# A gated network in pieces beside the value products of an attention stage

**Trace summary.** One profiled execution on the slowest core, in us unless ns is written; L12 is line 12 of the kernel. 1 busy time (PEld: TensorE's weight loads), 2 busy tenths in 40 slices (PEclk: granted clock), 3 DMA queues, 4 the chain that ended last, 5 costly groups with the idle time before them and its releaser, 6 DMA issues.

```text
span 989.6 us, 17011 instructions
## 1 busy us (share of the span) xinstructions
PE 856.6 (87%) x5944; PEld 572.4 (58%) x5944; DVE 664.9 (67%) x1574; ACT 429.3 (43%) x624; POOL 237.2 (24%) x279
## 2 busy tenths in 40 slices
PE   3789989898758989887898999979999989999997
PEld 2568787787736878764654554435444445444444
DVE  5653847657577574756267588857888877878961
ACT  3331322323033232222243466535666655666775
POOL 3751725525144242422121011100101000000010
PEclk9799999899869999999768799959999979989999
DMA  9000000000121121231212112211212112111000
GB/s 307 2 0 2 0 2 0 1 1 1 57 93 65 64 82 61 93 123 57 80 56 76 36 61 63 61 33 55 63 37 69 56 41 63 42 42 42 1 2 23
DMA packets 26241, 49.81 MB, mean 50 GB/s; under 512 B 3312, under 2 KB 12272, under 8 KB 25376
## 3 DMA queue, kind: packets, MB, share of 16 engines
q1 hardware_dynamic: 26160, 48.72, 15.6%
HBM read 33.77 MB, written 14.81 MB: 49 GB/s over the span
## 4 chain that ended last, share of the span: by engine, by line
PE 59%; DVE 20%; issue 9%; ACT 4%; DMA 2%; POOL 2%; SPq 0%; DVEq 0%; ACTq 0%; POOLq 0%
PE bank L768 15%; PE bank L728 14%; PE bank L436 11%; PE pairB L436 5%; PE pairA L436 5%; DVE mxp L1165 5%; PE pairB L748 3%; PE pairA L748 2%; DMA qs<-mT 1%; PE bank L777 1%; DVE tg L1028 1%; DVE hr L1033 1%; DVE stat L940 1%; DVE xn L949 1%; DVE hr L1151 1%
## 5 line engine op out<-in xcount | busy, mean ns | idle before, releaser
L1165 DVE TENSOR_REDUCE mxp<-bank 128x1 f32<-128x512 f32 x384 | 243.3, 683 | 36.2 <-PE bank L728 35.1
L728 PE MATMUL bank<-ks,qs 48*128 48x512 f32 (+3 forms) x640 | 236.0, 438 | 34.2 <-DVE mxp L1165 12.8
L915 ACT ACTIVATE pr<-pairA 128x1024 f32<-128x1024 f32 (+1 forms) x160 | 150.3, 939 | 156.8 <-PE pairA L748 155.9
L728 PEld LDWEIGHTS bank<-ks,qs 48*128 48x128 f32 x640 | 112.4, 200 | 146.5 <-issue 137.4
L768 PE MATMUL bank<-pr,vv 128*32 128x256 f32 (+1 forms) x2304 | 181.1, 402 | 0.0
L1304 POOL TENSOR_SCALAR_AFFINE_SELECT pr<-pr 128x256 f32<-128x256 f32 x128 | 51.6, 408 | 459.7 <-ACT pr L915 459.4
L915 ACT ACTIVATE pr<-pairB 128x1024 f32<-128x1024 f32 (+2 forms) x160 | 136.0, 850 | 24.2 <-PE pairB L748 18.6
L1170 DVE CUSTOM_DVE_ANT_0 junk<-bank,cmask 128x128 bf16<-128x128 f32 (+3 forms) x256 | 117.4, 485 | 31.3 <-PE bank L728 30.3
L748 PE MATMUL pairA<-qs,ks 49*128 49x512 f32 (+1 forms) x320 | 106.5, 461 | 7.4 <-DMA qs<-mT 7.2
L768 PEld LDWEIGHTS bank<-pr,vv 128*32 128x32 f32 x2304 | 69.3, 115 | 71.9 <-issue 35.3
L748 PE MATMUL pairB<-qs,ks 49*128 49x512 f32 (+2 forms) x320 | 86.4, 402 | 3.4 <-ACT pr L915 2.5
(11 more groups left out here) (150 smaller groups left out, 1155.0 us busy)
## 6 DMA issues: line engine op xcount, KB each, us to landing
ks<-scr_k SPq DMA_DIRECT2D x16, 392.0 KB
scr_q<-qks SPq DMA_DIRECT2D x24, 256.0 KB
scr_k<-qks SPq DMA_DIRECT2D x24, 256.0 KB
qs<-scr_q SPq DMA_DIRECT2D x64, 96.0 KB
ks<-scr_k SPq DMA_DIRECT2D x16, 294.0 KB
ks<-scr_k SPq DMA_DIRECT2D x16, 196.0 KB
out_y<-yo SPq DMA_DIRECT2D x16, 128.0 KB, 1.7
ks<-scr_k SPq DMA_DIRECT2D x16, 98.0 KB
```

Of the source, the lines that this page charges most:

```text
L728: pe.matmul(bank_of(step)[:, 0:w], qs[slot][rows, tiles(i)], k_stack(j, p)[rows, c * BLK:c * BLK + w], start=True, stop=True).then_inc(S[" ...
L915: act.activation(pr[:, g % 4, :, off:], gu[g % 2][:, :, off:], ACT.Exp, scale=QK_SCALE)\
L1165: dve.tensor_reduce(to, scores[:], AX_X, ALU.max).then_inc(S["mx_red"], 1)
```

**Timings so far.**

| | before |
|---|---|
| median of 3 | 989.78 us (988.46 to 1002.36) |
| profiled execution, its span | 991.33 us, 989.6 us |
| mean granted clock of TensorE | 0.922 |
| TensorE matmuls busy | 856.6 us (87%), 5944 instructions |
| VectorE busy | 664.9 us (67%) |
| ScalarE busy | 429.3 us (43%) |
| GpSimd busy | 237.2 us (24%) |
| chain that ended last | PE 59%, DVE 20%, issue 9%, ACT 4% |

**Task.**

```python
xn = _layernorm(x)
x = x + _L0_attn_ref(xn, ...) + _L0_ffn_ref(xn, ...)
xn = _layernorm(x)
x = x + _L1_attn_ref(xn, ...) + _L1_ffn_ref(xn, ...)

def _L1_ffn_ref(x, ...):              # the second gated network, inner width 704
    g = (xf @ gate_w.T) * gate_s
    u = (xf @ up_w.T) * up_s
    return ((silu(g) * u) @ down_w.T) * down_s
```

**Patch.** Token blocks 0 and 1 keep their second gated network in stage 2, spread over blocks 0, 1 and 2 (six, five and five steps). For token blocks 2 and 3 it is cut in 32 pieces: per block 6 gate products (`fg`), 6 up products (`fu`) and 4 down products (`dn`). Each takes one of the banks 1 to 3 in turn, and one stands before every second batch of value products, from the second batch on; a batch is two key tiles, and there are 160. The tanh, the two multiplications and the halving into high and low parts follow one to four users of those banks later. The full stop between the stages goes: its waits stand before the first use of the memory that they guard. The input of the network (`xT2`) and its weights live on into stage 3. The values get 17 columns per head instead of 32, so a value product writes 17 rows.

```diff
+FIRST_FFN = 2
+EVERY = 2
+RING = ("mx", "mt", "ct", "fa", "fb", "fg", "fu", "dn")
...
+    none = [()] * 6
+    filler = [[[s] for s in up0], [[s] for s in down0[:1]] + [[]] + [[s] for s in down0[1:] + up1[:3]],
+              [[s] for s in up1[3:4]] + [[]] + [[s] for s in up1[4:] + down1], none]
...
-        plan += [("f1", b, 0), ("q", b, 1), ("st", b, 0)] + nxt["qT'"]
-        plan += [("f1", b, 1), ("c", b)] + nxt["out"] + nxt["out'"]
-        plan += [("f1", b, 2), ("v", b, 0), ("f1", b, 3), ("k", b, 0)] + nxt["oT"] + [("f1", b, 4), ("k", b, 1)]
-        plan += [("st", b, 1)] + nxt["oT'"] + [("f1", b, 5)] + nxt["wo"] + nxt["wo'"] + [("v", b, 1)]
+        plan += fill[0] + [("q", b, 1), ("st", b, 0)] + nxt["qT'"]
+        plan += fill[1] + [("c", b)] + nxt["out"] + nxt["out'"]
+        plan += fill[2] + [("v", b, 0)] + fill[3] + [("k", b, 0)] + nxt["oT"] + [("k", b, 1)]
+        plan += [("st", b, 1)]
         if b == NB - 2:
             plan += [("ld", 0, p) for p in range(EARLY)]
-        plan += [("d1", b, 0)]
-        plan += nxt["xT"] + [("d1", b, 1)] + nxt["xT'"]
+        plan += nxt["oT'"] + fill[4] + nxt["wo"] + nxt["wo'"] + [("v", b, 1)]
+        plan += fill[5] + nxt["xT"] + nxt["xT'"]
...
+                plan.append(("at", batch))
...
-    return stage1_plan() + plan + [("into3",)] + loads[EARLY:] + first[1:] + plan3
+    return stage1_plan() + plan + first[:1] + weave(loads[EARLY:] + first[1:] + plan3)
+
+
+def weave(plan):
...
+    items = []
+    for b in range(FIRST_FFN, NB):
+        items += [(kind, b, m) for m in range(M1) for kind in ("fg", "fu")] + [()] + [("dn", b, i) for i in range(TPB)]
+    woven, users, due = [], 0, []
+
+    def flush(upto):
+        ready = [s for n, s in due if n <= upto]
+        due[:] = [(n, s) for n, s in due if n > upto]
+        woven.extend(ready)
+
+    def emit(s):
+        nonlocal users
+        if s[0] in RING:
+            flush(users)
+            users += 1
+        woven.append(s)
+
+    for s in plan:
+        if s[0] != "at":
+            emit(s)
+        elif items and s[1] % EVERY == 0:
+            s = items.pop(0)
+            if not s:
+                continue
+            if s[0] == "dn":
+                flush(users + 9)
+            emit(s)
+            if s[0] == "fg":
+                due += [(users + 1, ("ft", *s[1:])), (users + 2, ("fw", *s[1:]))]
+            elif s[0] == "fu":
+                due += [(users + 2, ("fr", *s[1:])), (users + 4, ("fh", *s[1:]))]
+            else:
+                due.append((users + 2, ("da", *s[1:])))
+    return woven
...
-        vv = sb("vv", [P, T // P, HEADS, 32], F32, s23)
+        vv = sb("vv", [P, T // P, HEADS, DH + 1], F32, s23)
...
-                        mm = pe.matmul(bank[0][32 * c:32 * c + 32, lo - hf * 2 * P:2 * P], vv[:, kt, 2 * p + e, :],
+                        mm = pe.matmul(bank[0][32 * c:32 * c + DH + 1, lo - hf * 2 * P:2 * P], vv[:, kt, 2 * p + e, :],
```

The products of a piece and what follows them on ScalarE and VectorE:

```diff
+                elif kind in ("fg", "fu"):
+                    _, b, m = step
+                    wait_bank(pe, step)
+                    w, done = (wg1, "gate_done") if kind == "fg" else (wu1, "up_done")
+                    product(pe, bank_of(step)[:], lambda a, k: w[:, a, k, tiles(m)], lambda a, k: xT2[:, b % 2, a, k, :], KD)\
+                        .then_inc(S[done], 1)
...
+                    act.activation(tg2[:, f % 2, :], bank_of(("fg", b, m))[:], ACT.Tanh, scale=gs1[:, m:m + 1])\
+                        .then_inc(S["tanh2_done"], 1)
...
+                    dve.scalar_tensor_tensor(tg2[:, f % 2, :], tg2[:, f % 2, :], 1.0, bank_of(("fg", b, m))[:],
+                                             ALU.add, ALU.mult).then_inc(S["w2_done"], 1)
...
+                    dve.scalar_tensor_tensor(hr2[:, f % 2, :], bank_of(("fu", b, m))[:], gus1[:, m:m + 1], tg2[:, f % 2, :],
+                                             ALU.mult, ALU.mult).then_inc(S["h2_raw"], 1)
```

More of the change, by code:

```diff
@@ L95 @@
 SIGNALS1 = {
-    "into2": [("ones_set", 1), ("vv_set", 2)], "into3": [],
+    "into2": [("ones_set", 1), ("vv_set", 1)],
     "w": [("w_hi", 1), ("w_lo", 1)],
@@ L115, in chain, with ffn @@
                 "wo'": [("wo", b, 1), ("ln2", b), ("xb2", b)], "xT": [("xT", b, 0)], "xT'": [("xT", b, 1)]}
+    def ffn(b):
+        return [("f1", b, m) for m in range(M1)], [("d1", b, 0), ("d1", b, 1)]
+    up0, down0 = ffn(0)
+    up1, down1 = ffn(1)
+    none = [()] * 6
+    filler = [[[s] for s in up0], [[s] for s in down0[:1]] + [[]] + [[s] for s in down0[1:] + up1[:3]],
+              [[s] for s in up1[3:4]] + [[]] + [[s] for s in up1[4:] + down1], none]
     plan = [("xb2", 0), ("xT", 0, 0), ("w2", 0), ("xT", 0, 1), ("w2", 1), ("w2", 2), ("w2", 3), ("w2s",), ("w2p", 5), ("w2", 4)]
     for b in range(NB):
+        fill = [list(group) for group in filler[b]]
         nxt = chain(b + 1) if b + 1 < NB else dict.fromkeys(chain(0), [])
@@ L239, in take @@
         return [head.pop(0) for _ in range(min(n, len(head)))]
-    hooks = [("q", b, 1), ("f1", b, 0), ("f1", b, 1), ("f1", b, 2), ("c", b), ("v", b, 0), ("f1", b, 3), ("k", b, 0),
-             ("f1", b, 4), ("k", b, 1), ("f1", b, 5), ("v", b, 1)]
+    hooks = {("q", b, 1): 2, ("c", b): 2, ("v", b, 0): 4, ("k", b, 0): 4, ("k", b, 1): 6, ("v", b, 1): len(head)}
     plan = []
     for s in plan2:
-        if s == ("d1", b, 1):
-            plan.append(first[0])
         plan.append(s)
[L249 to L252, removed]
-    return stage1_plan() + plan + [("into3",)] + loads[EARLY:] + first[1:] + plan3
+        plan += take(hooks.get(s, 0))
+    return stage1_plan() + plan + first[:1] + weave(loads[EARLY:] + first[1:] + plan3)
[31 more added lines that the diff above has]
+    return woven
 SIGNALS3 = {
@@ L260 @@
     "mt": [("m_turned", 1), ("m_neg", 1)],
+    "fg": [("gate_done", 1)],
+    "ft": [("tanh2_done", 1)],
+    "fw": [("w2_done", 1)],
+    "fu": [("up_done", 1)],
+    "fr": [("h2_raw", 1)],
+    "fh": [("h2_hi", 1), ("h2_lo", 1)],
+    "dn": [("down2_done", 1)],
+    "da": [("ffn_added", 1)],
     "sx": [("s_done", 1), ("p_exp", 1)],
@@ L335, in build @@
         s23 = ExitStack()
-        vv = sb("vv", [P, T // P, HEADS, 32], F32, s23)
+        vv = sb("vv", [P, T // P, HEADS, DH + 1], F32, s23)
         wo1 = sb("wo1", [P, 2, KD, D], F32R, s23)
+        wg1 = sb("wg1", [P, 2, KD, M1 * P], F32R, s23)
+        wu1 = sb("wu1", [P, 2, KD, M1 * P], F32R, s23)
+        wd1 = sb("wd1", [P, 2, M1, D], F32R, s23)
+        gs1 = sb("gs1", [P, M1], F32, s23)
+        gus1 = sb("gus1", [P, M1], F32, s23)
+        xT2 = sb("xT2", [P, 2, 2, KD, BLK], F32R, s23)
+        tg2 = sb("tg2", [P, 2, BLK], F32, s23)
+        hr2 = sb("hr2", [P, 2, BLK], F32, s23)
         s2, raw2_scope = ExitStack(), ExitStack()
+        raw2 = sb("raw2", [P, RAW2], F32, raw2_scope)
+        raw2_scope.close()
+        hT2 = sb("hT2", [P, 2, M1, BLK], F32R, s23)
+        sb("raw2_rest", [P, RAW2 - 2 * M1 * BLK], F32, s2)
         wq1 = sb("wq1", [P, 2, KD, D], F32R, s2)
@@ L342, in build @@
         wv1 = sb("wv1", [P, 2, D], F32R, s2)
-        wg1 = sb("wg1", [P, 2, KD, M1 * P], F32R, s2)
-        wu1 = sb("wu1", [P, 2, KD, M1 * P], F32R, s2)
-        wd1 = sb("wd1", [P, 2, M1, D], F32R, s2)
         ones_row = sb("ones_row", [HEADS, P], F32, s2)
-        gs1 = sb("gs1", [P, M1], F32, s2)
         us1 = sb("us1", [P, M1], F32, s2)
-        gus1 = sb("gus1", [P, M1], F32, s2)
         ds1 = sb("ds1", [P, D], F32, s2)
         bo1 = sb("bo1", [P, D], F32, s2)
-        xT2 = sb("xT2", [P, 2, KD, BLK], F32R, s2)
         cT = sb("cT", [P, BLK], F32R, s2)
[L354 to L357, removed]
         qks = sb("qks", [P, 2, 2, BLK], F32R, s2)
-        hT2 = sb("hT2", [P, 2, M1, BLK], F32R, s2)
         s2.close()
@@ L425, in stage2_over @@
         def stage2_over(eng):
-            for name, kinds in (("nat_done", "d1"), ("nat_free", "d1"), ("col_lo", "k"), ("T2_hi", "xT"), ("T2_lo", "xT"),
-                                ("h2_hi", "f1"), ("h2_lo", "f1"), ("o_gate", "out")):
+            for name, kinds in (("nat_done", "v"), ("nat_free", "v"), ("col_lo", "k"), ("xb2_done", "xb2")):
                 wait(eng, name, last(kinds))
@@ L469, in build @@
                      "out": "nat_free", "wo": "nat_free", "v": "nat_free", "d1": "nat_free",
-                     "mx": "mx_red", "mt": "m_neg", "ct": "cx_norm", "fa": "fin_lo", "fb": "fin_sum"}
+                     "mx": "mx_red", "mt": "m_neg", "ct": "cx_norm", "fa": "fin_lo", "fb": "fin_sum",
+                     "fg": "w2_done", "fu": "h2_raw", "dn": "ffn_added"}
+        freed_in = {"fg": "fw", "fu": "fr", "dn": "da"}
         banks_of, before_in_bank = {}, {}
@@ L496, in wait_bank, with ffn_step @@
             for user in before_in_bank[step]:
-                wait(pe, bank_free[user[0]], user)
+                wait(pe, bank_free[user[0]], (freed_in.get(user[0], user[0]), *user[1:]))
+        def ffn_step(kind, f):
+            b, m = divmod(f, M1)
```

(73 more changed lines are left out.)

**Estimate beforehand.** TensorE was taken as the bound in both stages. 990 - 45 (block stage) + 37 (attention stage: 55 of products, less 14 idle filled and 4 clock) - 4 (full stop) = 978; predicted 975 us, range 953 to 996.

**Effect.** The edit cost 12.1% of the run time.

The changed kernel takes 1,112.66 us (median of 4, 1,101.07 to 1,118.73) against 989.12 us of the kernel before on the same chip: a ratio of 1.1207, 95% interval 1.11 to 1.1313, 12% slower.

The account below looks back on a forecast made before the run.

Parts of the forecast that it names:

- 45 us off the block stage: Block stage: moving two blocks of network, 55 us of TensorE, saves only 45 us, as the network also covered waits.
- 55 us of products: Attention stage: the moved matmuls, unchanged in count, cost 55 us of TensorE there, before idle time filled.
- 14 us back for idle time filled: Attention stage, about 500 to 700 us: pieces fill 14 us of TensorE's 20 us idle there.
- 4 us for a better clock: Attention stage: full-array products among the narrow ones make the clock sag less, saving 4 us.
- 4 us for the full stop between the stages: Between block and attention stages: dropping the full stop gives perhaps 4 us.
- its way to the slower side: Attention stage: held banks stall the maxima, 2 us per piece beyond products, 32 pieces, near 1,010 us; slower 0.12.
- What follows a product, counted as free: 21 us: Attention stage: VectorE's passes for 12 gated tiles and eight small additions, near 21 us, fit its free time.
- its 10 to 16 us in 50 free: Attention stage: VectorE has 10 to 16 us of every 50 free.
- the length of VectorE's passes: Attention stage: two VectorE passes of about 0.75 us for each of 12 gated tiles.
- narrower values do nothing that can be measured: Value products: 17 columns instead of 32 counted as nothing.

**Why the prediction was wrong.**

The prediction was 975 us (953 to 996), and the kernel took 1,112.66 us. It took 45 us off the block stage, added 55 us of products to the attention stage, took 14 us back for idle time filled and 4 us for a better clock, and 4 us for the full stop between the stages.

**The main cause: banks freed too late, and a clock that falls with it.** The prediction gave the wait for a piece's bank only as its way to the slower side, 2 us for each of 32 pieces, and left it out of the sum. That was the failed step. (By its own numbers that way ends at 978 + 64 = 1,042 us, and not at the 1,010 us that it named.) Three of TensorE's banks go round among the maxima, the small steps and the pieces. The step with which VectorE frees a piece's bank was placed in VectorE's order behind the results of the next two users of the banks, so the third, which needs this bank, met it still held: TensorE waited so for all 32 pieces, 49.4 us in all. With these steps, and the tanh ahead of them, put one user sooner, and TensorE's order untouched, the kernel took 1,032.66 us instead of 1,112.66 us (ratios to before 1.044 and 1.1207). That is 80 us of the loss by the medians, 76 us by the ratios. In the traces it is 71 us of the attention stage: 26 us of idle TensorE, and 45 us in which it is busy longer with the same matmuls, at granted clocks of 0.71, 0.81, 0.86 and 0.95 in its four query blocks, where the kernel with the sooner place had 0.83, 0.91, 0.98 and 0.99. Moving VectorE's steps alone gave 1,046.52 us.

The records know two levels of that clock, 1.2 and 2.4 GHz, so a mean of 0.71 is 58% of the time at the lower one. The Trainium skill, TensorE: Matmul & The Clock Gate, section "A second HAM failure mode: psum-queue depth-cycling", describes a kernel whose cycling through banks leaves short idle times between groups of matmuls, so that the clock goes back and forth between its levels. The trace agrees in kind: 32 waits for 32 pieces, 1.5 us in the mean, and a clock 0.04 to 0.12 lower than with these waits cut to 20, of 18.3 us in all. That the waits lower the clock is inferred from this pairing; no run changed the clock alone.

**Idle time filled, 14 us: none was.** With the pieces' products alone, and nothing after them or waiting for their banks, the kernel took 1,012.73 us; without the pieces it took 962.46 us. In the traces the attention stage differs by 54.5 us, and by 48.9 us from a second trace without pieces, so the products cost about the 55 us that they were taken at. TensorE's idle time in the stage is 45.6 us with them, and 43.2 and 42.7 us without. The likely reason, which no run tests, is that the idle time seen before stood in short stretches that a product put at a fixed place of the order doesn't meet.

**What follows a product, counted as free: 21 us.** The tanh, the multiplications and additions at their sooner place bring the attention stage from 530.0 to 550.8 us. Of this 13.0 us are idle TensorE, beside 18.3 us of waits for a piece's bank that are left; the rest is busy time, at a clock of 0.91 for 0.95 in the second query block. So a held bank has its part in this too, and no run separates it from VectorE's load. That load was higher than the prediction read it: its 10 to 16 us in 50 free were an average that takes in stretches with a low clock. Where the clock was full, VectorE (the third pair of numbers) was busy near nine tenths, as the kernel before shows:

```profile
580.00:600.00 20.00, 18.64 (x177) 9.81 (x166) 17.39 (x54) 13.49 (x20) 3.27 (x8) 1.00 0.21 61
600.00:620.00 20.00, 18.68 (x176) 9.61 (x174) 17.40 (x54) 13.61 (x19) 3.27 (x8) 1.00 0.21 62
620.00:640.00 20.00, 18.02 (x146) 8.98 (x146) 18.00 (x46) 11.93 (x16) 2.45 (x6) 0.97 0.22 63
```

**49 us off the block stage (45 and 4 for the full stop): only 18 to 21 us came off.** It went from 209.8 to 192.2 us, and to 189.3 us in the run without pieces. Token block 0 took 52.8 us before and 53.3 us after, with 175 matmuls for 246. Blocks 1 and 2 took 46.3 us each before, and 47.0 and 43.9 us after, with 210 matmuls for 246: their network had filled waits of the chain of projections, transposes and normalisations, at full clock. What it left behind became idle time, and the clock in these blocks fell from 1.00 to 0.86 and 0.93. Most of what came off came from the last block, whose time to the last values fell from 37.2 to 25.5 us. From there to the first finished context, where the full stop had stood, it was 23.6 us before and 19.7 us after, though 72 down products (9 us) had also gone from there. No run puts the full stop back, so its own share stays open. Taking token block 1's network out of the kernel without pieces too, 28 us of products, lowered it from 962.46 to 950.12 us, or from 0.9685 to 0.9603 of the kernel before, which is 8 us.

**The better clock, 4 us: the sign was wrong** while the banks were held. With the banks freed sooner the clock was above that of before in the attention stage (0.91 for 0.87 in its second query block, 0.98 for 0.94 in the third), but without any pieces it was so too (0.88 and 0.98). So little of the rise can be put down to full products among narrow ones.

**What held:** the price of the products in sum, the length of VectorE's passes (0.74 and 0.68 us, taken at 0.75), and that narrower values do nothing that can be measured: that edit alone gave a ratio of 0.9965 (0.9924 to 1.0006).

The attention stage adds up in the traces: 475.5 us without pieces, + 54.5 for the products, + 20.8 for what follows them at the sooner place, + 70.9 for the late place, is 621.7 us. That it took 489.9 us before and 475.5 us without pieces goes with a higher clock at the same number of matmuls (0.82 for 0.72, 0.88 for 0.87, 0.98 for 0.94 and 1.00 for 0.97 in the four query blocks). Part of this is spread between executions, as the second trace of the stage without pieces shows 481.1 us; why the clock was higher in the rest stays open.

**What to carry to other kernels.**

Where several kinds of work share a ring of n banks, look at where the step that frees a bank stands in the order of the engine that frees it: if it stands behind the results of n - 1 later users, the n-th has to wait for the last of them first. Here, with n = 3, it met a held bank 32 times of 32, even where VectorE had stood idle just before. Before moving work from one stage to another, ask what each stage would take without it: here the stage held up by a chain gave back 18 to 21 us for 55 us of products, and the stage in which TensorE was nine tenths busy took them at about full price. A wait on TensorE can cost more than its length, if its clock falls with it; here 26 us of idle time came with 45 us of slower matmuls.

**What the runs showed of the hardware.**

A lower clock went with short waits. None of the 32 waits for a piece's bank was longer than 2.5 us; in the query block j = 1 TensorE was busy 81% of the time with them, at a mean clock of 0.81, and 86% and 0.91 with the banks freed one user sooner.

In the block stage the clock went with how full it was: 1.00 in blocks with 41.0 of 46.3 us busy, 0.86 with 36.8 of 47.0, and 0.72 with 23.1 of 39.0.

The time of one and the same kernel follows that clock: 13 executions of the kernel before on one chip lie between 985.95 us at a mean of 0.936 and 1,002.73 us at 0.903.

A weight load of 17 columns took 100 ns in the mean and one of 32 columns 115 ns, 2304 of each, in the kernel before with narrower values and in the kernel before, at a mean clock of 0.926 and 0.922. By the Trainium skill, TensorE: Matmul & The Clock Gate, section "LDWEIGHTS (loading the stationary operand)", the time goes with the number of columns; an estimate by its formula (columns over 1.2, in ns) is 27 and 14 ns, 13 ns apart. The traces are near the difference, with 15 ns, and far from the whole, and the kernel's time didn't move by it.
